# Windowed attention of a decoder block: five-place folding, spreading, mask and bias rearranged across the engines

### What is the reference?

```python
x = x + _L0_attn_ref(_layernorm(x), Wq, bq, Wk, bk, Wv, bv, Wo, bo)
x = x + _L0_xattn_ref(_layernorm(x), ctx_1024, ctx_1024, ...)     # mLSTM
x = x + _L0_ffn_ref(_layernorm(x), ...)                           # two layers
# _L0_attn_ref:
q, k, v = proj(Wq, bq), proj(Wk, bk), proj(Wv, bv)                # 16 heads of 8
scores = einsum('bhqd,bhkd->bhqk', q, k) / sqrt(8)
band = (j >= i - 2) & (j <= i + 2)
attn = softmax(where(band, scores, -1e9))
out = einsum('bhqk,bhkd->bhqd', attn, v)
return einsum('bsd,ed->bse', out, Wo) + bo
```

### What does the change do?

The fold uses a matrix of 32 columns for each place instead of 80; places 0 and 1 go to rows 0 to 31 of the result, 2 and 3 to rows 32 to 63, 4 to rows 64 to 79, and the order is 0, 2, 4, 1, 3. The spread multiplies only the 32 rows of the place's pair (16 for place 4), places 0 and 2 as one pair, 1 and 3 as another. VectorE takes two of the five products, with the query read from PSUM and its bias added in the same instruction; GpSimd takes three. The window mask is added by a bf16 matmul of the mask with the identity ahead of the turned scores, which then accumulate on it; the maximum, the subtraction, the sum and the normalization read PSUM, and the exponentials are written to PSUM. The output bias, split in two parts, comes by two matmuls into PSUM ahead of the output projection, in place of an addition on GpSimd. The normalization's shift is made by four instructions instead of one. The order of the parts within a step changes on all engines. In the mLSTM three waits name other semaphores, and the bf16 identity is made in the first stage. The core of the diff (the removed bodies stand in the kernel above and are mostly left out; the order of ScalarE's step is left out too):

```diff
-    winfold = sb("winfold", [P, WIN, WIN * AH])
+    winfold = sb("winfold", [P, WIN, 2 * AH])
...
+    mask16 = sb("a_mask16", [P, WIN * AH], BF16)
+    first_row = sb("a_first_row", [P, P], F32R)
+    bo_hi, bo_lo = sb("a_bo_hi", [P, D], F32R), sb("a_bo_lo", [P, D], F32R)
...
-    LAG = 4
+    scores = ps_score[:, 0:GT * WIN * AH]
+    by_place = scores.rearrange("p (j w h) -> p j w h", j=GT, w=WIN)
+    by_head = scores.rearrange("p (j w h) -> p j h w", j=GT, w=WIN)
+    SPREAD = ((0, 2), (1, 3), (4,))
+    PLACED = (0, 2, 1, 3, 4)
...
+        def turn(g):
+            pe.wait_ge(s_h, GT * (g + 1))
+            wait(pe, s_scT, g - 1)
+            for j in range(GT):
+                mm = pe.transpose(ps_turn[:, j * P:(j + 1) * P], h[:, j, :], c("ident"))
+            mm.then_inc(s_turned, 1)
...
+        def project(g, n):
+            pe.wait_ge(s_hT, g + 1)
+            wait(pe, (s_q, s_k, s_v)[n], g)
+            if n == 0:
+                wait(pe, s_prod_d, 2 * g)
+            pe.matmul(ps_qkv[:, n, :], t[("wq", "wk", "wv")[n]], hT[:, :], start=True, stop=True).then_inc(s_qkv, 1)
+
+        def fold(g):
+            pe.wait_ge(s_prod_d, 2 * (g + 1))
+            pe.wait_ge(s_prod_p, 3 * (g + 1))
+            pe.wait_ge(s_hT, min(g + 2, N))
+            if g == 0:
+                pe.wait_ge(s_fold_in, 16)
+            for w in (0, 2, 4, 1, 3):
+                at = w // 2 * 2 * AH
+                mm = pe.matmul(ps_turn[at:at + 2 * AH, :], winfold[:, w, :], prod[:, w, :], start=(w % 2 == 0),
+                               stop=(w % 2 == 1 or w == WIN - 1), skip_group_check=True)
+            mm.then_inc(s_folded, 1)
+
+        def token_scores(g):
+            pe.wait_ge(s_scT, g + 1)
+            wait(pe, s_pn, g)
+            if g == 0:
+                pe.wait_ge(s_made, 2)
+            pe.matmul(scores, t["ident16"][:], mask16[:].unsqueeze(1).broadcast_to([P, GT, WIN * AH]), start=True,
+                      stop=False, skip_group_check=True)
+            for j in range(GT):
+                mm = pe.matmul(ps_score[:, j * WIN * AH:(j + 1) * WIN * AH], scT[:, j * P:(j + 1) * P],
+                               c("ident")[0:WIN * AH, 0:WIN * AH], start=False, stop=True, skip_group_check=True)
+            mm.then_inc(s_sc, 1)
+
+        def probs_turn(g):
+            pe.wait_ge(s_pn, g + 1)
+            wait(pe, s_res, g - 1)
+            for j in range(GT):
+                mm = pe.transpose(ps_pT[:, j * P:(j + 1) * P],
+                                  pnorm[:, j, :, :].rearrange("p w h -> p (w h)"), c("ident"))
+            mm.then_inc(s_pturned, 1)
+
+        def spread(g, n):
+            if g == 0 and n == 0:
+                pe.wait_ge(s_cast, 1)
+            pe.wait_ge(s_plo, g + 1)
+            wait(pe, s_pv, (WIN * g, WIN * g + 2, WIN * g + 3)[n])
+            for part, start in ((p_hi, True), (p_lo, False)):
+                for w in SPREAD[n]:
+                    rows = slice(w // 2 * 2 * AH, min(w // 2 * 2 * AH + 2 * AH, WIN * AH))
+                    mm = pe.matmul(ps_spread[:, w // 2 % 2, :], winspread_r[rows, w, :], part[rows, :], start=start,
+                                   stop=not start, skip_group_check=True)
+            mm.then_inc(s_spread, 1)
+
+        def output(g):
+            pe.wait_ge(s_plo, min(g + 2, N))
+            if g == 0:
+                pe.wait_ge(s_made, 5)
+            wait(pe, s_res, g)
+            for part in (bo_hi, bo_lo):
+                pe.matmul(ps_out, first_row[:], part[:].unsqueeze(1).broadcast_to([P, GT, D]), start=part is bo_hi,
+                          stop=False, skip_group_check=True)
+            pe.wait_ge(s_acc, 4 * (g + 1))
+            for j in range(GT):
+                mm = pe.matmul(ps_out[:, j, :], attnT[:, j * P:(j + 1) * P], t["wo"], start=False, stop=True,
+                               skip_group_check=True)
+            mm.then_inc(s_out, 1)
...
         def step(i):
+                spread(i - 3, 0)
             if live(i, 4, N):
+                output(i - 4)
+            if live(i, 0, N):
+                turn(i)
             if live(i, 3, N):
+                spread(i - 3, 1)
+            if live(i, 0, N):
+                project(i, 0)
+            if live(i, 1, N):
+                fold(i - 1)
             if live(i, 3, N):
+                spread(i - 3, 2)
+            if live(i, 2, N):
+                probs_turn(i - 2)
+            if live(i, 0, N):
+                project(i, 1)
+            if live(i, 1, N):
+                token_scores(i - 1)
+            if live(i, 0, N):
+                project(i, 2)
...
+                act.activation(scores, score[:].rearrange("p j w h -> p (j w h)"), ACT.Exp,
+                               scale=float(AHD) ** -0.5).then_inc(s_exp, 1)
...
+        def stats(g):
+            for n, (lo, hi) in enumerate(XPARTS):
+                if lo == g:
+                    dve.wait_ge(s_x[n], 16)
+            norm_stats(dve, nm, X, g)
+
+        def shifts(g):
+            dve.wait_ge(nm.s_rstd, g + 1)
+            wait(dve, s_h, GT * g)
+            for j in range(GT):
+                dve.tensor_scalar(shift[:, j:j + 1], nm.meanvar[:, j, 0:1], nm.rstd[:, j:j + 1], -1.0, ALU.mult,
+                                  ALU.mult).then_inc(s_shift, 1)
+
+        def window_product(g, w):
+            dve.wait_ge(s_q, g + 1)
+            dve.wait_ge(s_k, g + 1)
+            wait(dve, s_folded, g)
+            dve.scalar_tensor_tensor(out=in_tokens(prod[:, w, :]), in0=in_tokens(ps_qkv[:, 0, :]),
+                                     scalar=t["abias"][:, 0:1], in1=kpad[:, :, w:w + SEQ],
+                                     op0=ALU.add, op1=ALU.mult).then_inc(s_prod_d, 1)
+
+        def largest(g):
+            dve.wait_ge(s_sc, g + 1)
+            dve.tensor_reduce(smax[:], by_head, X_AXIS, ALU.max).then_inc(s_max, 1)
+
+        def shifted(g):
+            dve.wait_ge(s_max, g + 1)
+            wait(dve, s_exp, g)
+            dve.tensor_tensor(score[:], by_place, over(smax[:]), ALU.subtract).then_inc(s_sub, 1)
+
+        def inverse_sum(g):
+            dve.wait_ge(s_exp, g + 1)
+            dve.tensor_reduce(ssum[:], by_head, X_AXIS, ALU.add).then_inc(s_sum, 1)
+            dve.wait_ge(s_sum, g + 1)
+            dve.reciprocal(sinv[:], ssum[:]).then_inc(s_inv, 1)
+
+        def normalized(g):
+            dve.wait_ge(s_inv, g + 1)
+            wait(dve, s_pturned, g)
+            dve.tensor_tensor(pnorm[:], by_place, over(sinv[:]), ALU.mult).then_inc(s_pn, 1)
+
+        def low_part(g):
+            dve.wait_ge(s_phi, g + 1)
+            dve.tensor_tensor(p_lo[:], ps_pT, p_hi[:].bitcast(F32), ALU.subtract).then_inc(s_plo, 1)
+
         def weighted(g, w):
+            dve.wait_ge(s_spread, len(SPREAD) * g + (1, 2, 1, 2, 3)[w])
+            dve.wait_ge(s_v, g + 1)
+            wait(dve, s_acc, 4 * (g - 1) + (1, 2, 1, 3, 4)[w])
+            dve.tensor_tensor(in_tokens(pv[:, w, :]), in_tokens(ps_spread[:, w // 2 % 2, :]),
                               vpad[:, g % 4, :, w:w + SEQ], ALU.mult).then_inc(s_pv, 1)
 
+        def residual(g):
+            dve.wait_ge(s_out, g + 1)
+            dve.tensor_tensor(group_rows(X, g), ps_out[:], group_rows(X, g), ALU.add).then_inc(s_res, 1)
...
         def step(i):
+            if i == 1:
+                dve.wait_ge(s_small, 16)
+            if live(i, 0, N):
+                stats(i)
             if live(i, 4, N):
                 weighted(i - 4, 4)
             if live(i, 3, N):
+                low_part(i - 3)
+            if live(i, 0, N):
+                shifts(i)
+            if live(i, 2, N):
+                largest(i - 2)
+            if live(i, 1, N):
+                window_product(i - 1, 0)
             if live(i, 3, N):
+                weighted(i - 3, 0)
+            if live(i, 2, N):
+                shifted(i - 2)
             if live(i, 3, N):
+                weighted(i - 3, 2)
+            if live(i, 1, N):
+                window_product(i - 1, 1)
+            if live(i, 2, N):
+                inverse_sum(i - 2)
             if live(i, 3, N):
                 weighted(i - 3, 1)
+            if live(i, 4, N):
+                residual(i - 4)
+            if live(i, 2, N):
+                normalized(i - 2)
             if live(i, 3, N):
+                weighted(i - 3, 3)
...
+        sums = [acc[:, 0, :], acc[:, 1, :], acc[:, 2, :], attnT[:, :]]
+
+        def add(g, n):
+            w = PLACED[n]
+            pool.wait_ge(s_pv, WIN * g + n + 1)
+            if n > 1:
+                pool.wait_ge(s_acc, 4 * g + n - 1)
+            if n == WIN - 1:
+                wait(pool, s_out, g)
+            pool.tensor_tensor(sums[n - 1], pv[:, PLACED[0], :] if n == 1 else sums[n - 2], pv[:, w, :],
+                               ALU.add).then_inc(s_acc, 1)
+
+        def window_product(g, w):
+            pool.wait_ge(s_q, g + 1)
+            pool.wait_ge(s_k, g + 1)
+            wait(pool, s_folded, g)
```

(82 more changed lines are left out.)

91 lines of the change are left out of this document (10 added, 81 removed).

### What does the profiler show before the change?

How to read it: one execution, slowest core, us unless ns; L and a number is a source line. 1 busy time by engine, 2 the same in 40 slices (tenths; PEclk the granted TensorE clock), 3 DMA queues, 4 the chain that set the end, 5 groups by cost and what they waited for, 6 DMA issues and landing times.

```text
span 887.6 us, 23658 instructions
## 1 busy us (share of the span) xinstructions
PE 786.0 (89%) x8856; PEld 595.9 (67%) x8864; DVE 694.6 (78%) x1480; ACT 494.9 (56%) x1156; POOL 561.9 (63%) x566
## 2 busy tenths in 40 slices
PE   4788885599896799999999689999999999986996
PEld 1244443387784587878878567867888787865885
DVE  4588853477774899999999759869999999974994
ACT  4334311146563677777777544457777777763441
POOL 4276762233432788889888634548898988972441
PEclk8899885555555799999999979999999999996999
DMA  9200000011120000000000000000000000000011
GB/s 285 46 1 0 1 0 1 0 38 37 39 65 1 1 3 3 3 2 2 3 3 1 2 2 1 1 1 2 3 3 2 3 3 3 2 3 1 25 37 36
DMA packets 27839, 14.70 MB, mean 17 GB/s; under 512 B 17792, under 2 KB 25088, under 8 KB 27728
## 3 DMA queue, kind: packets, MB, share of 16 engines
q1 hardware_dynamic: 27056, 12.32, 5.3%
q10 hardware_dynamic: 672, 0.88, 0.3%
HBM read 11.10 MB, written 2.10 MB: 15 GB/s over the span
## 4 chain that ended last, share of the span: by engine, by line
POOL 35%; PE 28%; issue 20%; DVE 11%; ACT 5%; POOLq 1%; DMA 0%; DVEq 0%; ACTq 0%
POOL c_rot L1243 11%; POOL c_rsum L1253 10%; POOL c_pnorm L1234 7%; PE ps L232 4%; PE ps L1346 4%; PE ps L645 2%; PE ps L1321 2%; PE ps L1323 2%; PE ps L1322 2%; DVE a_prod L365 2%; POOL c_ssc L1228 2%; PE ps L219 2%; POOL a_acc L466 1%; PE ps L266 1%; POOL X L896 1%
## 5 line engine op out<-in xcount | busy, mean ns | idle before, releaser
L1253 POOL TENSOR_TENSOR c_rsum<-c_rcos,c_rsin 128x512 f32<-128x512 f32 x128 | 160.9, 1279 | 19.7 <-DVE c_rsin L1161 19.7
L1243 POOL TENSOR_TENSOR c_rot<-c_rsum,c_inv 128x512 f32<-128x512 f32 x128 | 130.8, 1042 | 7.5 <-ACT c_inv L1115 3.9
L1160 DVE TENSOR_TENSOR c_rcos<-ps,c_costab 128x512 f32<-128x512 f32 x128 | 87.9, 687 | 30.4 <-ACT c_sq L1090 29.9
L981 PE MATMUL ps<-wqkv_hi,c_x_hi 128*128 128x512 f32 x192 | 88.5, 461 | 10.9 <-DVE c_x_lo L1187 10.5
L1234 POOL TENSOR_TENSOR c_pnorm<-c_prob,c_sinv 128x512 f32<-128x512 f32 x64 | 66.7, 1042 | 40.1 <-DVE c_sinv L1200 40.1
L1090 ACT ACTIVATE c_sq<-ps 128x512 f32<-128x512 f32 x128 | 75.3, 589 | 26.0 <-PE ps L983 22.4
L1161 DVE TENSOR_TENSOR c_rsin<-ps,c_sintab 128x512 f32<-128x512 f32 x128 | 87.2, 681 | 0.0
L1096 ACT ACTIVATE c_qkT<-ps 128x512 f32<-128x512 f32 x128 | 76.1, 595 | 3.6 <-PE ps L1067 3.6
L1192 DVE TENSOR_REDUCE c_ss<-c_sq 128x16 f32<-128x1024 f32 x64 | 77.4, 1209 | 0.0
L982 PE MATMUL ps<-wqkv_lo,c_x_hi 128*128 128x512 f32 x192 | 76.9, 400 | 0.0
L983 PE MATMUL ps<-wqkv_hi,c_x_lo 128*128 128x512 f32 x192 | 76.8, 400 | 0.0
(11 more groups left out here) (181 smaller groups left out, 2012.1 us busy)
## 6 DMA issues: line engine op xcount, KB each, us to landing
b_ctxT<-in_ctxT SPq DMA_DIRECT2D x8, 256.0 KB, 3.0
ctxpad<-in_ctx SPq DMA_DIRECT2D x32, 64.0 KB, 2.6
out<-Y SPq DMA_DIRECT2D x8, 256.0 KB, 2.3
wqkv<-in_wqkv SPq DMA_DIRECT2D x2, 768.0 KB, 7.8
w<-in_w SPq DMA_DIRECT2D x2, 341.0 KB, 5.7
X<-in_x SPq DMA_DIRECT2D x2, 256.0 KB, 5.5
X<-in_x SPq DMA_DIRECT2D x1, 512.0 KB, 8.7
lwo<-in_lwo SPq DMA_DIRECT2D x2, 256.0 KB, 6.1
```

Of the source, the lines that this page charges most:

```text
L981: pe.matmul(out, x_hi[:, g % 2, :], w_hi[:, cols], start=True, stop=False)
L1160: dve.tensor_tensor(rcos[:, heads], qk[:, heads], costab[:, heads], ALU.mult).then_inc(s_rcos, 1)
L1243: pool.tensor_tensor(rot[:, heads], rsum[:, heads], inv[:, heads].unsqueeze(2).broadcast_to([P, LH, LHD]), ALU.mult).then_inc(s_rot, 1)
L1253: pool.tensor_tensor(rsum[:, heads], rcos[:, heads], rsin[:, heads], ALU.add).then_inc(s_rsum, 1)
```

### How long did it take before?

| | before |
|---|---|
| median of three executions | 889.39 us |
| lowest to highest | 885.95 to 889.9 us |
| the profiled execution | 889.54 us |
| its span | 887.6 us |
| TensorE matmuls busy | 786.0 us, 89% |
| VectorE busy | 694.6 us, 78% |
| GpSimd busy | 561.9 us, 63% |
| ScalarE busy | 494.9 us, 56% |
| mean granted clock of TensorE | 0.877 of full speed |

### Faster or slower?

New time over old: 0.9491, so faster.

The changed kernel takes 842.07 us (median; 841.58 to 844.26), the kernel before 887.67 us in the same session: 45.6 us less, ratio 0.9491, 95% interval 0.9456 to 0.9526. The forecast was 865 us, in a range of 850 to 881.

What follows compares the result with a forecast made beforehand. The prediction held TensorE and VectorE both near their limit in the windowed attention, tied by waits. A step of 15.3 us becoming 12.6 saves 2.7 us in nine steps, 24 us: 889.4 - 24 gives 865 us, range 850 to 881.

Steps and rivals of the forecast that it cites:

- both sit near the limit: Windowed attention, 71 to 88 us: TensorE busy 14.91 us of 17, VectorE 15.14, tied by waits; a cut must reach both.
- Waits between engines remain, so I expect 12.6 us a step: Windowed attention: step falls from 15.3 to 12.6 us, 2.7 us less in nine steps, 24 us.
- near 11: TensorE's work per windowed-attention step: about 3.5 us less net after fold, spread, bias and mask, standing near 11 us.
- 1.7 to 2.6 forecast: Fold on TensorE in three column groups: 4 to 6 pass times, 1.7 to 2.6 us, instead of 5.10 us.
- The spread was priced at 0.43 us a pass: Spread on TensorE in row groups: six times 0.43, 2.6 us, where ten passes made 4.3 us.
- about 11: VectorE's work per windowed-attention step: 13.6 us become about 11, through products from PSUM, no mask addition and cheaper normalizing.
- about 0.5 us less was forecast: VectorE's normalizing in the windowed attention no longer reads two SBUF operands, saving about 0.5 us a step.
- The step of 15.28 us that the sum began from: Windowed attention before the change: one step taken as 15.3 us, between probability turnings at 85.62 and 100.90 us.
- The strongest way to the other side: Windowed attention: fewer busy columns halve TensorE's clock, 11 us become 22, time about 940 us; slower overall given 0.08.
- gives back almost nothing: The tail of the windowed attention, mixed with the mLSTM, adds almost no gain; later stages only move.

### Why was the prediction right and wrong?

The direction was right, the size only about half of what came: 24 us were forecast, 45.6 measured, and 842.07 us lie outside the range of 850 to 881.

The main cause of the measured outcome is the new order of the steps: it takes TensorE's waits away, so that TensorE's own work sets the step and every shortening of it counts. With all the new work but the old order the kernel took 882.84 us, 4.4 us less than before; with the new order and the same 80-row spread 846.96 us. The forecast priced the work; of the order it said only that waits remain. Not run was the new order with all of the old work. Nearest to it is the changed kernel with the serial fold and the 80-row spread put back: 863.14 us, 25 us less than before. So about 25 of the 45.6 us need neither the packed fold nor the packed spread, and the packed fold gives nearly all of the rest, but only in this order.

Point by point:

- TensorE and VectorE "both sit near the limit": half right. At full clock the old step was 14.3 us, with TensorE at 12.5 us of work in it (14.91 of 17 us busy) and VectorE at 12.7 (15.14 of 17). What held it was latency, a loop of waits through several engines: GpSimd's two products and four additions, the output projection, the passes up to the key projection, the copy of the key, 14.30 us in the trace of the old kernel. The fold was not on it: it ended 0.46 us before the output projection could start. With the new work in the old order a loop of the same kind, again without the fold, took 14.29 us. With TensorE's waits in the old kernel filled, the loop through the fold took 14.32 us too, 0.44 of them fillers. So there are two loops of nearly the same length, and shortening the fold by 2.55 us in the old kernel gave 6.3 us in all, about what the low clock had added to its steps (6.2 us, an estimate). In the new order the same shortening gave 20.4 us (19 by the two ratios). There the turning of the normalized input and the projections run a step earlier, and the first addition stands a step ahead of the other three.
- "Waits between engines remain, so I expect 12.6 us a step": this is the step that failed. The measured step is 10.27 us, with TensorE busy for 16.96 us of 17. Putting the serial fold back lengthened the step by 2.46 us of the fold's 2.55, so TensorE alone sets it.
- TensorE's work, "near 11": it is 10.25 us. The sum behind that number does not add up: 14.91 us are busy time in 17 us, and in the step of 15.28 us that is 13.4 us, which less 3.5 gives 9.9. The fold was right (1.91 us; 1.7 to 2.6 forecast). The Trainium skill, page TensorE: Matmul & The Clock Gate, section Part 3: Packing small matmuls, gives a measured speedup of 2.38 times for three column tiles. Here 4.46 to 1.91 us is 2.3 times, so the trace agrees, though five multiplications share three tiles here and the fullest tile has two of them, which allows 2.5 times at best. The spread was priced at 0.43 us a pass, a duration read where the clock was mostly at its lower level (0.64 of full speed in 105 to 110 us); at full clock passes start 0.22 us apart, and putting the 80 rows back cost 0.25 us a step. In all that is 4.9 us by the medians, 3 by the two ratios, whose intervals overlap, and 0.7 us where the serial fold was back as well. The scores were overlooked: the four turning passes (0.28 us) became eight float32 passes (0.85) and the mask (0.14). The measured work fell from 12.5 to 10.25 us, by 2.3 and not by 3.5; that the result lies near 11 is luck.
- VectorE, "about 11": it is 9.6 us (15.91 of 17 us). Products from PSUM took 743 ns on average against 1028 from SBUF (a mean of 677 to 1802 ns, with half of them at 687 or less), and with the products alone read from SBUF again the kernel took 848.62 us, 6.5 us more. The normalization fell from 1151 to 482 ns (about 0.5 us less was forecast); that the two reductions fell from about 700 to 485 ns each was not counted.
- The step of 15.28 us that the sum began from was itself read at a clock of 0.90. At full clock the old step was 14.3, so its seven steps between first and last fold lost about 106.3 - 7 x 14.3 = 6.2 us to the clock. The strongest way to the other side, that fewer busy columns would lower the clock, went the opposite way: in the changed kernel it was 1.00 from the start to 88 us. When TensorE's waits in the old kernel were filled with idle work, the clock went to 1.00 and the last fold started 7.4 us earlier, so filling the waits was enough to hold it. The new order takes the waits away and with them this loss.
- The tail "gives back almost nothing": this failed too. From the last fold to the mLSTM's first output it fell from 62.0 to 53.1 us, 8.9 us. With the new work in the old order it took 61.9 us (120.7 to 182.6), with the new order and the 80-row spread 54.9 us (89.9 to 144.8): here too it is mostly the order. Which of its moves does it is open.

Together, on the profiled executions: 38.9 us between first and last fold (6.2 of them clock) and 8.9 us in the tail, 47.8 us. Not settled: which of the moves the new order needs. One move alone, the output projection behind the key and value projections on TensorE, made the old order slower (893.16 us), because a loop of 17.4 us through VectorE's and ScalarE's programs took over, at a clock of 0.80. How the 6.3 us of the packed fold in the old kernel are shared between step, start and tail is open too.

### What carries over to other kernels?

When no engine is busy all the time, follow the chain of waits until it returns to the same instruction: the length of that loop is the step, and work that is not on it is free to stay. Ask of a new order whether it cuts such a loop in two over the steps, and look for a second loop of nearly the same length, since shortening one then gives next to nothing; reorder all engines together. Take the price of a TensorE pass only from a stretch with the granted clock at 1.00, and count the loss of clock that waits cause as part of what removing them gives.

### What did the runs show of the hardware?

- Short waits went with a lower TensorE clock. In a steady step of the old kernel (56 to 71 us) TensorE had four waits of 0.29 to 0.60 us, 1.9 us of 14.3 together, and the mean clock of the stretches from 54 to 122 us was 1.00, 1.00, 0.90 and 0.80; with the waits filled by 128-column matmuls it was 1.00 in all four. With the new work in the old order (TensorE busy for 14.12, 13.94 and 13.57 us of 17 in the stretches from 54 to 105 us) it was 0.90, 0.80 and 0.90. The busy time alone does not tell the clock: in the old kernel 14.91 us of 17 went with 1.00 and 15.45 with 0.80.
- VectorE and GpSimd slow each other when VectorE reads two operands from SBUF: on average VectorE's product took 743 ns from PSUM, 1028 and 1261 from SBUF, GpSimd's 1215 against 1408 (with VectorE's operand back in SBUF) and 2016 (old mix). The means hide two cases: in the old kernel VectorE's product took 677 to 1802 ns and GpSimd's 1272 to 2581, and at 59.15 us one of GpSimd's took 2577 ns while two of VectorE's beside it took 678 each; from PSUM VectorE's stood at 741 to 751 ns. The Trainium skill, GPSIMD Engine Reference, section 1. Specifications, names this contention for VectorE instructions with two SBUF inputs; the runs agree.
- A reduction of 128x320 over a strided view took 490 ns from PSUM and 704 ns from SBUF (means of eight), though it has one operand.
- The ten float32 passes of a fold in three column tiles took 1.91 us, the time of 4.3 serial passes of 0.446 us; the two fullest tiles have four of the ten passes each.
